# Attention with a looped pair of heads, written out as one sequence of 16 units

## The diff under test

The loop over two pairs of heads is written out: one sequence of 16 units over all four heads, with plain counts on every semaphore in place of counts relative to the pass. Steps are gathered into rounds, one step a round, save that the last two of a unit (the narrowest, 256 and 128 columns of queries) form one round and share one probability buffer, the last one in its unused left columns. Values run three rounds behind scores instead of two steps, and there are six probability buffers instead of five. The next-to-last step has one score event and one exponential for all four heads instead of two. The copy of a head's v columns into a tile of its own is gone; the value matmuls read the tile of all heads. SyncE's loads are unrolled in the same way: the k of head h waits for the scores of head h-2, a block of q for the scores of the same block of head h-1.

```diff
-        NP_SLOT = 5
+        NP_SLOT = 6
         k_stack = [sb(f"k_stack{s}", [KROWS, T], F32R, sbk) for s in range(2)]
         q_stack = [sb(f"q_stack{j}", [KROWS, G, TB], F32R, sbk) for j in range(NB)]
-        v_cur = [sb(f"v_cur{s}", [P, NT, D], F32, sbk) for s in range(2)]
...
-        steps = []
-        for hh in range(2):
-            for j in range(NB):
-                for i in range(TT * (j + 1)):
-                    steps.append((hh, j, i))
-        EXTRA = ((3, 8),)
-        LAG = 2
+        LAG = 3
+        EXTRA = (8,)
+        steps = [(h, j, i) for h in range(KV) for j in range(NB) for i in range(TT * (j + 1))]
         NS = len(steps)
-        assert NS % NP_SLOT == 0
...
+        rounds = []
+        for k in range(NS):
+            if last_of_unit(k):
+                rounds[-1].append(k)
+            else:
+                rounds.append([k])
+        N_ROUNDS = len(rounds)
+        round_of = {k: m for m, ks in enumerate(rounds) for k in ks}
+
+        def held(k):
+
+            return prob[round_of[k] % NP_SLOT], (0 if last_of_unit(k) else first_q(k))
+
+
+        events = []
+        for m, ks in enumerate(rounds):
+            for k in ks:
+                events += [(m, k, 0, G)] if diag(k) >= TT // 2 else [(m, k, 0, G // 2), (m, k, G // 2, G)]
+        NEV = len(events)
+        first_event = {}
+        for e, (m, k, _, _) in enumerate(events):
+            first_event.setdefault(m, e)
+        first_event[N_ROUNDS] = NEV
+
+        def events_to(k):
+
+            return max(e for e in range(NEV) if events[e][1] == k) + 1
+
+        def score_out(e):
+
+            _, k, g0, g1 = events[e]
             w = TB - first_q(k)
-            if diag(k) >= TT // 2:
-                return pair[e % 3][:, 0, 0:n_heads * w].rearrange("p (g t) -> p g t", g=n_heads)
-            return pair[e % 3][:, 0:n_heads, first_q(k):TB]
-
-        ev = [0]
-        for k in range(NS):
-            ev.append(ev[k] + len(groups(k)))
-        NEV = ev[NS]
+            if diag(k) == TT - 1:
+                return pair[e % 3][:, 0, :].rearrange("p (g t) -> p g t", g=G)
+            if diag(k) == TT // 2:
+                return pair[e % 3].rearrange("p b (g t) -> p (b g) t", g=2)
+            return pair[e % 3][:, 0:g1 - g0, first_q(k):TB]
...
-                    pool.wait_ge(S["pv_done"], hp * NS + end_of(hh, NB - 1))
-                    pool.tensor_copy(v_cur[hh][:, :, :], v_all[:, :, bass.ds((hp * 2 + hh) * D, D)]
-                                     ).then_inc(S["v_ready"], 1)
-                    for k in range(NS):
-                        if steps[k][0] != hh or diag(k) < 0:
-                            continue
-
-                        pool.wait_ge(S["exp_done"], hp * NEV + ev[k + 1])
-                        pool.sem_inc(S["passed"], 1)
-                        p = prob[k % NP_SLOT][:, :, first_q(k):first_q(k) + P]
-                        pool.affine_select(out=p, in_=p, compare_op=ALU.is_ge, fill=0.0, base=0,
-                                           pattern=[[0, G], [1, P]], channel_multiplier=-1
-                                           ).then_inc(S["mask_done"], 1)
+            for k in range(NS):
+                if diag(k) >= 0:
+
+                    pool.wait_ge(S["exp_done"], events_to(k))
+                    p, c0 = held(k)
+                    p = p[:, :, c0:c0 + P]
+                    pool.affine_select(out=p, in_=p, compare_op=ALU.is_ge, fill=0.0, base=0,
+                                       pattern=[[0, G], [1, P]], channel_multiplier=-1
+                                       ).then_inc(S["mask_done"], 1)
...
-            with act.Fori(0, KV // 2) as hp:
-                for k in range(NS):
-                    before = k - NP_SLOT
-                    if before < 0:
-
-
-                        act.wait_ge(S["pv_done"], hp * NS + NS + before + 1)
-                    if not sum_on_pe(before % NS):
-                        act.wait_ge(S["added"], hp * NADD + NADD + adds[before % NS] - (NADD if before < 0 else 0))
-                    q0 = first_q(k)
-                    for n, (g0, g1) in enumerate(groups(k)):
-                        e = ev[k] + n
-                        act.wait_ge(S["scored"], hp * NEV + NEV + e + 1)
-                        a(prob[k % NP_SLOT][:, g0:g1, q0:TB], score_out(e, k, g1 - g0), ACT.Exp, scale=SCALE
-                          ).then_inc(S["exp_done"], 1)
+            for e, (m, k, g0, g1) in enumerate(events):
+                if m >= NP_SLOT and e == first_event[m]:
+
+
+                    act.wait_ge(S["pv_done"], m - NP_SLOT + 1)
+                    freed = [n for n in rounds[m - NP_SLOT] if not sum_on_pe(n)]
+                    if freed:
+                        act.wait_ge(S["added"], adds[freed[-1]])
+                p, c0 = held(k)
+                act.wait_ge(S["scored"], e + 1)
+                a(p[:, g0:g1, c0:c0 + TB - first_q(k)], score_out(e), ACT.Exp, scale=SCALE
+                  ).then_inc(S["exp_done"], 1)
...
+            def scores(e):
+
+                m, k, g0, g1 = events[e]
+                h, j, i = steps[k]
+                if i == 0 and g0 == 0:
+                    pe.wait_ge(q_loaded[j], h * 64 + 64)
+                    if j == 0:
+                        pe.wait_ge(k_loaded[h % 2], h // 2 * 48 + 48)
+                if e in (1, 2):
+                    pe.wait_ge(S["f_taken"], (NB - 1) * TT + 2 * e)
+                if e >= 3:
+                    pe.wait_ge(S["exp_done"], e - 2)
+                keys, to = k_stack[h % 2][:, i * P:(i + 1) * P], score_out(e)
+                w = TB - first_q(k)
+                n = max(1, TB // w) if diag(k) >= TT // 2 else 1
+                for g in range(g0, g1, n):
+                    last = mm_(to[:, g - g0:g - g0 + n, :], keys, q_stack[j][:, g:g + n, first_q(k):TB],
+                               start=True, stop=True)
+                last.then_inc(S["scored"], 1)
+
+            def values(k):
+
+                h, j, i = steps[k]
+                q0, u = first_q(k), unit(k)
+                p, c0 = held(k)
+                pe.wait_ge(S["exp_done"], events_to(k))
+                if diag(k) >= 0:
+                    pe.wait_ge(S["mask_done"], masks[k])
+                if i == 0:
+                    if u:
+                        pe.wait_ge(S["sums_taken"], u)
+                    if u == 0:
+                        pe.wait_ge(S["v_copied"], NT)
+                if sum_on_pe(k):
+                    if first_on_pe(k) and u:
+                        pe.wait_ge(S["y_made"], u)
                     for g in range(G):
-                        last = mm_(y_bank[u % 2][g * D:(g + 1) * D, q0:TB], v_cur[hh][:, i, :], p[:, g, q0:TB],
-                                   start=(i == 0), stop=last_of_unit(k))
+                        mm_(sum_bank[u % 2][g * D:(g + 1) * D, q0:TB], ones32[:, :], p[:, g, c0:c0 + TB - q0],
+                            start=first_on_pe(k), stop=False, skip_group_check=True)
+                for g in range(G):
+                    last = mm_(y_bank[u % 2][g * D:(g + 1) * D, q0:TB], v_all[:, i, h * D:(h + 1) * D],
+                               p[:, g, c0:c0 + TB - q0], start=(i == 0), stop=last_of_unit(k))
+                if k == rounds[round_of[k]][-1]:
                     last.then_inc(S["pv_done"], 1)
 
-                def end_sums(k):
-
-                    hh, j, _ = steps[k]
-                    u = hh * NB + j
-                    pe.wait_ge(S["added"], hp * NADD + NADD + adds[k])
-                    for g in range(G):
-                        last = mm_(sum_bank[u % 2][g * D:(g + 1) * D, :], ones32[:, :], acc[u % 2][:, g, :],
-                                   start=False, stop=True, skip_group_check=True)
-                    last.then_inc(S["sum_done"], 1)
-
-
-                for n in range(len(groups(0))):
-                    scores(0, n)
-                for k in range(NS + LAG - 1):
-                    if k + 1 < NS:
-                        scores(k + 1, 0)
-                    if k + 1 >= LAG:
-                        values(k + 1 - LAG)
-                        if last_of_unit(k + 1 - LAG):
-                            end_sums(k + 1 - LAG)
-                    if k + 1 < NS and len(groups(k + 1)) > 1:
-                        scores(k + 1, 1)
+            def end_sums(k):
+
+                u = unit(k)
+                pe.wait_ge(S["added"], adds[k])
+                for g in range(G):
+                    last = mm_(sum_bank[u % 2][g * D:(g + 1) * D, :], ones32[:, :], acc[u % 2][:, g, :],
+                               start=False, stop=True, skip_group_check=True)
+                last.then_inc(S["sum_done"], 1)
+
+
+            for m in range(N_ROUNDS + LAG):
+                todo = list(range(first_event[m], first_event[m + 1])) if m < N_ROUNDS else []
+                for e in todo[0:1]:
+                    scores(e)
...
```

(167 more changed lines are left out.)

## The program it belongs to

```
xn = layernorm(x)                                   # x: (1, 2048, 512)
q = (xn @ Wq).reshape(b, t, 4, 4, 32); k, v = ...   # 16 query heads, 4 key/value heads of 32
scores = einsum('bqhgd,bkhd->bhgqk', q, k) * scale; masked causally
w = softmax(scores); y = einsum('bhgqk,bkhd->bqhgd', w, v)
s = y @ Wo
g = silu(xn @ W.T + b + lora_update)                # top-2 of 8 gated LoRA experts
out = x + s * g
```

## Baseline

| | before |
|---|---|
| median of 3 runs | 592.48 us (586.14 to 595.9) |
| span of the profiled execution | 584.1 us |
| TensorE matmul busy | 542.8 us, 93% |
| VectorE busy | 374.4 us, 64% |
| ScalarE busy | 338.4 us, 58% |
| GpSimd busy | 110.0 us, 19% |
| exponentials, line 530 | x304, mean 933 ns |
| additions into acc, line 964, full width | x84, mean 2281 ns |
| masks, line 444 | x64, mean 990 ns |
| chain that ended last | TensorE 83%, GpSimd 6%, issue 3% |

### Its profile

The page is one execution under the profiler, slowest core; times in us unless marked ns, Lnnn a source line. Parts: engine busy times, 40 slices in busy tenths (PEclk is TensorE's granted clock), DMA queues, the critical chain, the costliest instruction groups (busy, mean ns, idle before and its releaser), DMA issues.

```text
span 584.1 us, 9542 instructions
## 1 busy us (share of the span) xinstructions
PE 542.8 (93%) x3324; PEld 302.5 (52%) x3324; DVE 374.4 (64%) x448; ACT 338.4 (58%) x438; POOL 110.0 (19%) x107
## 2 busy tenths in 40 slices
PE   6999999999859989999989969998998998998996
PEld 6888888888623434333334323343333343434885
DVE  6484553742417686958596952776895867795654
ACT  4423523333038777867777835785885876888220
POOL 2540000000311120042121031203005102008540
PEclk9999999999959989999999995998999998999999
DMA  6960503214294202052202042012002000004542
GB/s 202 374 218 16 166 1 114 66 37 144 65 225 99 57 1 56 0 109 58 57 1 56 1 108 61 21 35 48 9 1 55 2 1 1 1 1 145 177 165 91
DMA packets 23584, 44.46 MB, mean 76 GB/s; under 512 B 2768, under 2 KB 3792, under 8 KB 23120
## 3 DMA queue, kind: packets, MB, share of 16 engines
q1 hardware_dynamic: 23536, 43.82, 26.0%
HBM read 28.87 MB, written 14.94 MB: 75 GB/s over the span
## 4 chain that ended last, share of the span: by engine, by line
PE 83%; POOL 6%; issue 3%; DMA 2%; ACT 2%; SPq 1%; DVE 1%; POOLq 0%; ACTq 0%
PE banks L679 24%; PE banks L703 21%; PE banks L606 10%; PE banks L589 10%; PE banks L739 7%; POOL prob L444 5%; PE banks L700 4%; PE banks L713 2%; ACT prob L530 2%; PE banks L676 2%; PE banks L559 1%; DMA g_all<-in_wq 1%; DMA q_stack<-shift_scr 1%; PE banks L575 1%; POOL y_s0l L452 1%
## 5 line engine op out<-in xcount | busy, mean ns | idle before, releaser
L530 ACT ACTIVATE prob<-banks 128x1024 f32<-128x1024 f32 (+2 forms) x304 | 268.0, 933 | 108.0 <-PE banks L679 86.0
L964 DVE TENSOR_TENSOR acc<-acc,prob 128x2048 f32<-128x2048 f32 (+1 forms) x84 | 191.6, 2281 | 16.5 <-POOL prob L444 10.1
L679 PE MATMUL banks<-q_stack,k_stack 98*128 98x512 f32 (+1 forms) x512 | 156.4, 424 | 13.1 <-DMA q_stack<-shift_scr 7.7
L703 PE MATMUL banks<-prob,v_cur 128*32 128x512 f32 (+3 forms) x1280 | 154.2, 555 | 13.4 <-POOL prob L444 13.1
L679 PEld LDWEIGHTS banks<-q_stack,k_stack 98*128 98x128 f32 x512 | 87.4, 193 | 133.9 <-ACT prob L530 98.8
L444 POOL TENSOR_SCALAR_AFFINE_SELECT prob<-prob 128x512 f32<-128x512 f32 x64 | 62.1, 990 | 308.3 <-ACT prob L530 308.3
L703 PEld LDWEIGHTS banks<-prob,v_cur 128*32 128x32 f32 x1280 | 29.9, 110 | 66.0 <-issue 40.6
L974 DVE STREAM_TRANSPOSE sumT<-banks 128x512 f32<-128x512 f32 x16 | 11.5, 717 | 73.0 <-PE banks L713 73.0
L964 DVE TENSOR_TENSOR acc<-prob 128x2048 f32<-128x2048 f32 (+1 forms) x16 | 34.4, 2149 | 1.9 <-POOL prob L444 1.9
L700 PE MATMUL banks<-prob,ones 128*32 128x128 f32 (+3 forms) x352 | 30.3, 418 | 4.7 <-POOL prob L444 4.7
L606 PE MATMUL banks<-wT_h,xT_h 128*128 128x512 f32 x64 | 25.8, 402 | 0.0
(11 more groups left out here) (140 smaller groups left out, 618.1 us busy)
## 6 DMA issues: line engine op xcount, KB each, us to landing
q_stack<-q_scr SPq DMA_DIRECT2D x48, 256.0 KB
x_re<-in_x SPq DMA_DIRECT2D x4, 1024.0 KB, 6.3
out<-o_st SPq DMA_DIRECT2D x16, 256.0 KB, 2.2
x_all<-in_x SPq DMA_DIRECT2D x3, 1024.0 KB, 14.1
k_stack<-k_scr SPq DMA_DIRECT2D x12, 256.0 KB, 6.2
x_all<-in_x SPq DMA_DIRECT2D x4, 256.0 KB, 3.7
g_all<-in_wq SPq DMA_DIRECT2D x1, 1024.0 KB, 7.8
g_all<-in_wT SPq DMA_DIRECT2D x1, 1024.0 KB, 12.4
```

What stands on the lines that cost most here:

```text
L530: a(prob[k % NP_SLOT][:, g0:g1, q0:TB], score_out(e, k, g1 - g0), ACT.Exp, scale=SCALE).then_inc(S["exp_done"], 1)
L679: last = mm_(to[:, g - g0, :], keys, q_stack[j][:, g, first_q(k):TB], start=True, stop=True)
L703: last = mm_(y_bank[u % 2][g * D:(g + 1) * D, q0:TB], v_cur[hh][:, i, :], p[:, g, q0:TB], start=(i == 0), stop=last_of_unit(k))
L964: v.tensor_tensor(to[:, :, q0:TB], before[:, :, q0:TB], p[:, :, q0:TB], ALU.add).then_inc(S["added"], 1)
```

## Timing with the edit

New time over old: 0.934, so faster.

The changed kernel takes 551.23 us (median of four executions, 550.43 to 551.44), against 591.8 us (586.14 to 595.9) for the kernel before, timed beside it: ratio 0.934, 95% interval 0.930 to 0.938. That is faster, by 40.6 us, and outside the range of 562 to 581 us: the gain is nearly twice the 22.5 us forecast.

What follows compares the result with a forecast made beforehand. The prediction took TensorE to bound the attention, at 2.12 us a full step; 13 us of mask waits, 5.5 us of seam and 4 us of clock made 22.5 us off 592.5, so 570 us, range 562 to 581 us.

Steps and rivals of the forecast that it cites:

- of the 5 us that the clock lost, 4: Behind the seam between the loop's two passes: unrolling wins back 4 of 5 us lost to a lower granted clock.
- Waits for the mask, 13 of 16.4 us: On the diagonal steps: three rounds of lag remove 13 of the 16.4 us that TensorE idled for the causal mask.
- The seam, 5.5 us of standing: Between the loop's two passes, after head 1: unrolling removes the whole 5.5 us in which TensorE did nothing.
- The sixth buffer, the merged exponential and the wide v tile: In the attention: one buffer more, two exponentials merged and values read from wide v should cost nothing on TensorE's path.
- The way to the other side: At eight new units: instruction supply stalls TensorE some 2 us each, ScalarE starves half a microsecond; about 594 us; slower 0.03.

## Looking back

### Why the prediction was wrong

The direction held, and so did the two places where time was looked for, the waits for the causal mask and the seam between the two passes of the loop; the size did not. The changed kernel takes 551.2 us where 570 us was forecast, so 40.6 us came off instead of 22.5. Against the forecast's terms, read from one profiled execution of each kernel: idle time of TensorE fell by 20.9 us, where 18.5 had been counted; clock gave back 10.4 us, where 4 had been counted; 3.2 us more lie between the two spans and are put down to no row; and the medians lie 6.1 us further apart than the two spans.

- **Main cause.** The attention is bound by TensorE, and it had gaps: 23.4 us of idle time from 180 us to its end, and behind the longer gaps stretches at a lower granted clock, 11.9 us of clock lost in the profiled execution (1.5 us of it inside a gap). After the change the two are 2.5 and 0.0 us. Together they make 31.3 of the 34.5 us between the profiled spans of 584.1 and 549.6 us: 10.8 us of it at the seam (5.5 us of standing, 5.3 us of clock) and 20.5 us elsewhere, mostly waits for the causal mask and the slow stretches behind them (15.4 us of idle time, 5.1 us of clock).
- **The failed step: "of the 5 us that the clock lost, 4".** The prediction charged the clock at the seam of the loop alone, and gave no reason for leaving out the waits for the mask. Four of these were 1.7 us long in the profiled execution, and three of them were followed by 4 us at a clock of 0.59 to 0.68, some 1.7 us lost at each, 5 us in all; the sum had no term for them. That longer waits for the mask lower the clock was shown directly: with the loop written out and each unit's first mask done twice, the kernel took 589.2 us instead of 571.1, 18 us more, while idle time rose by 9.2 us in the profiled execution, and the mean granted clock was 0.959 to 0.976 in ten executions, where it had been 0.985 to 0.988. Which of the waits the clock falls behind is not settled by their length.
- **The second failed step: quantities from one execution were taken off the median of others.** The profiled execution, with a span of 584.1 us, was one of the fastest: other executions with that span were timed at about 586 us, and the median was 592.5 us. The spread between executions of the kernel before goes with the clock: on the chip of the experiments they ranged from 584.9 us at a mean granted clock of 0.968 to 594.8 us at 0.954. The changed kernel ran at 0.983 to 0.988 and within 1 us of itself. A typical execution before, at 0.96 and 590 us, lost about 23.6 us to the clock over its span, the changed one 6.6 us (0.012 x 549.6), so by this estimate about 17 us of the 40.6 came from the clock, where 4 had been counted. The estimate holds the first stage too, and clock lost while TensorE stood.
- **Waits for the mask, 13 of 16.4 us.** The gain was put slightly too low. They were 17.8 us over the whole span and are 1.1 us, or 1.9 us with four waits of 0.2 us that the view calls issue and that end just behind a mask. The masks themselves became slower, not faster, with a median of 1580 ns after and 637 before; the third round of lag and the pair only give them time. With the lag of three put into the looped kernel alone, the value matmuls waited for no mask at all, the sums on TensorE still for 4.8 us, and the kernel took 574.5 us.
- **The seam, 5.5 us of standing.** This term held. Its clock came to about 5.3 us net of the idle part (6.8 lost from 348 to 364 us, 1.5 of it while standing). With the lag of three in the loop it was worse, 7.2 us of standing and 10.2 us of lost clock. It belongs to the branch back: cutting the unrolled order at the same place, with no branch, cost 3.4 us (554.7 us), and the trace's record of TensorE's branch is 6.51 us long in the kernel before and 8.20 us with the lag of three.
- **The parts do not add up singly, and the prediction's split would not have held either.** Writing out the loop alone brought 20 us (571.1 us) and the lag alone 17 us (574.5 us), and both took away the slow stretches behind the masks. In the first the mask ahead of such a stretch no longer started inside an addition of VectorE; in the second TensorE had slack. From 571.1 us the rest of the change brings 20 us more. Taken away singly from the changed kernel, the third round of lag is worth 8.2 us (559.4 us) and pairing the last two diagonal steps 9.3 us (560.5 us). The prediction had no term for pairing beyond the mask's slack, and how it earns all of its 9.3 us stays open: 4.9 us are idle time of TensorE, most of it waits for the mask, and its matmuls are 6.0 us busier without the pairs, for no reason that the trace shows. The sixth buffer, the merged exponential and the wide v tile, which the prediction put at nothing, were not tried by themselves.
- **The way to the other side.** Supply of instructions to the longer program was named as the strongest way to lose. With the loop written out alone, no wait for issue at TensorE's matmuls appeared in the attention. If code was waited for anywhere, it was at the branch back of the looped kernel; that was not tested.

### What to carry to other kernels

When TensorE bounds a stage, read the granted clock in slices of a few microseconds behind each wait, not only behind the largest: in the kernel before, three of four gaps of 1.7 us lost another 1.7 us to the clock, which is as much again. Slack on the waits (one more round of lag, one more buffer) can then be worth up to twice the idle time that it removes. A loop over a long body can cost its engine microseconds at the way back (5.5 and 7.2 us of standing here). A wait that the profile calls "issue" is worth a look at the tile it reads: four of them here ended 0.1 us behind a mask. Take differences from the execution that was profiled, or bring them to the median by the clock of each execution, and mistrust a sum of effects that share one cause.

### What the runs showed of the hardware

- **The clock.** TensorE's granted clock has two levels, 1.2 and 2.4 GHz (0.5 and 1.0 in the rows). It stayed at 1.00 through waits of up to 1.2 us in the kernel with the loop written out alone (17.8 us of idle time, none lost). It fell behind three of four waits of 1.7 us in the kernel before. In the kernel with a doubled mask it fell behind two of four waits of 2.4 us and one of four of 1.7 us, and once behind waits of 0.7 and 1.2 us, 3 us apart. Behind the stand of 5.5 us it was low until about 362 us, behind that of 7.2 us until about 363 us. The Trainium skill, page "TensorE: Matmul & The Clock Gate", Part 1, says that the gate is set "based on how busy the PE has been recently". The traces agree in this: every low stretch from 180 us to the end of the attention began in such a wait or within 2 us behind one. Executions of the kernel before differ, with mean clocks of 0.954 to 0.968.
- **Masks beside additions.** The same mask took 631 ns at least and 2578 ns at most in the kernel before. A piece of the chain of the kernel before:

```profile
212.83 2.57 POOL prob L444
```

and its timeline of VectorE and GpSimd at that place (start, duration):

```profile
207.95 6.95 DVE L964 TENSOR_TENSOR acc<-acc,prob 128x2048 f32<-128x2048 f32 x3
212.81 3.17 POOL L444 TENSOR_SCALAR_AFFINE_SELECT prob<-prob 128x512 f32<-128x512 f32 x2 [20.35 <-ACT prob L530]
```

Three additions of 2.3 us end at 214.90 us, so the third began shortly before the mask, and the mask ended only at 215.40 us. The Trainium skill, page "SBUF — State Buffer", section "Who interferes with whom", says that a VectorE instruction with two inputs in SBUF and a GpSimd instruction that reads SBUF exclude each other, the one that issues second waiting in full. This case agrees: 2.57 us for a mask that starts inside an addition of 2.3 us, 0.63 us for one that starts between two (at 214.34 us, with the loop written out alone).
- **A loop's way back.** It cost TensorE 5.5 us of standing in one kernel and 7.2 us in another, at the one place where the loop of two passes goes back. The Trainium skill, page "Advanced Engine Details and Errata", section "Sequencer and Instruction Queues", has about 108 ns for a compare and branch. The record of this branch agrees with that only where the loop ends, with 0.08 us; on the way back it is 6.51 and 8.20 us, and the measurement decides. The other engines' branches back took 0.04 to 0.06 us. What TensorE's branch waited for was not tried.
